# Right factors of a pairwise product copied by DMA instead of spread by TensorE, in an eight-core recommendation kernel

**Trace summary.** One profiled execution on the slowest core, in us unless ns is written; L12 is line 12 of the kernel. 1 busy time (PEld: TensorE's weight loads), 2 busy tenths in 40 slices (PEclk: granted clock), 3 DMA queues, 4 the chain that ended last, 5 costly groups with the idle time before them and its releaser, 6 DMA issues.

```text
span 208.1 us, 3112 instructions; the slowest of 8 cores (205.9 to 208.1 us)
## 1 busy us (share of the span) xinstructions
PE 196.4 (94%) x934; PEld 153.6 (74%) x934; DVE 135.9 (65%) x438; ACT 111.4 (54%) x359; POOL 132.1 (63%) x145
## 2 busy tenths in 40 slices
PE   5973999999999999999999999999999999999995
PEld 4853998655777677777777777777776778887993
DVE  2519957764956656767676767877777899775001
ACT  3520836425656566586656667726464575784012
POOL 3747661134859776979887697886847689883000
PEclk9997599999999999999999999999999999999999
DMA  5989400844400000000000000000000000000000
GB/s 114 260 218 300 138 0 2 254 167 170 164 0 0 2 3 2 0 0 0 5 0 0 0 0 2 0 3 0 0 0 0 8 0 0 0 0 0 3 0 0
DMA packets 3414, 9.45 MB, mean 45 GB/s; under 512 B 1099, under 2 KB 1484, under 8 KB 3398
## 3 DMA queue, kind: packets, MB, share of 16 engines
q1 hardware_dynamic: 2774, 8.87, 14.1%
q0 software_dynamic: 480, 0.12, 0.7%
q10 hardware_dynamic: 144, 0.26, 0.4%
HBM read 9.25 MB, written 0.00 MB: 44 GB/s over the span
## 4 chain that ended last, share of the span: by engine, by line
PE 81%; DVE 6%; ACT 4%; another core or an unknown queue 3%; issue 3%; DMA 2%; DVEq 0%
PE y_ps L901 16%; PE y_ps L893 16%; PE y_ps L898 16%; PE x_ps L867 11%; PE g_ps L780 5%; PE y_ps L1007 4%; PE g_ps L910 4%; PE g_ps L849 4%; ACT scaled L556 3%; DVE emb L641 2%; DMA ids_sb<-in_ids 2%; DVE scaled L630 1%; DVE acc L752 1%; DVE products L700 1%
## 5 line engine op out<-in xcount | busy, mean ns | idle before, releaser
L556 ACT ACTIVATE scaled<-y_ps,x_t 128x128 f32<-128x128 f32 x292 | 83.3, 368 | 56.1 <-PE y_ps L901 52.1
L752 DVE SCALAR_TENSOR_TENSOR acc<-y_ps,x_t,acc 128x128 f32<-128x128 f32 x300 | 84.5, 343 | 21.4 <-PE y_ps L901 20.4
L454 POOL TENSOR_TENSOR scaled<-scaled 128x512 f32<-128x512 f32 x57 | 73.3, 1285 | 36.8 <-ACT scaled L556 34.8
L893 PE MATMUL y_ps<-w_hi,x_hi 128*128 128x512 f32 (+1 forms) x160 | 72.8, 455 | 0.4 <-ACT x_hi L546 0.4
L901 PE MATMUL y_ps<-w_hi,x_lo 128*128 128x512 f32 (+1 forms) x160 | 62.6, 391 | 0.1
L898 PE MATMUL y_ps<-w_lo,x_hi 128*128 128x512 f32 (+1 forms) x160 | 62.3, 390 | 0.0
L893 PEld LDWEIGHTS y_ps<-w_hi,x_hi 128*128 128x128 f32 x160 | 30.1, 188 | 12.3 <-issue 3.5
L898 PEld LDWEIGHTS y_ps<-w_lo,x_hi 128*128 128x128 f32 x160 | 30.2, 189 | 10.3 <-issue 4.1
L901 PEld LDWEIGHTS y_ps<-w_hi,x_lo 128*128 128x128 f32 x160 | 30.1, 188 | 7.6 <-DVE x_lo L705 1.3
L867 PE MATMUL x_ps<-products,w_sb 117*128 117x512 f32 (+2 forms) x70 | 29.3, 510 | 0.0
L415 POOL DMA_INDIRECT emb<-in_tbl,ids_sb x15 | 15.0, 997 | 8.9 <-issue 3.5
(11 more groups left out here) (108 smaller groups left out, 157.8 us busy)
## 6 DMA issues: line engine op xcount, KB each, us to landing
w_sb<-in_w SPq DMA_DIRECT2D x3, 832.0 KB, 4.5
g_sb<-in_w SPq DMA_DIRECT2D x2, 768.0 KB
wt_sb<-in_wt SPq DMA_DIRECT2D x1, 768.0 KB, 4.9
w_sb<-in_tables SPq DMA_DIRECT2D x1, 640.0 KB
w_sb<-in_tables SPq DMA_DIRECT2D x1, 512.0 KB
g_sb<-in_w SPq DMA_DIRECT2D x1, 512.0 KB
wt_sb<-in_wt SPq DMA_DIRECT2D x1, 512.0 KB, 5.3
g_sb<-in_w SPq DMA_DIRECT2D x1, 448.0 KB
```

The source lines that it names most:

```text
L454: nc.gpsimd.tensor_tensor(total, total, scaled[:, k, n, :], ALU.add).then_inc(pool_step, 1)
L556: end = nc.scalar.activation(scaled[:, g % 2, i, m * H:(m + 1) * H], y_ps[:, (NBANK * g + n) % YRING, m * H:(m + 1) * H], ACT.Copy, scale= ...
L752: nc.vector.scalar_tensor_tensor(into, y, x, into, ALU.mult, ALU.add).then_inc(stepped, 1)
L893: mm(out, hi, w1_hi[:, cols], start=True, stop=False)
```

**Timings so far.**

| what | value |
|---|---|
| median of 3 runs (range) | 210.33 us (209.82 to 211.45) |
| profiled execution: its time, its slowest core's span | 209.91 us, 208.1 us |
| TensorE busy, 90 to 130 us | 39.99 of 40.00 us |
| VectorE / ScalarE / GpSimd busy, same stretch | 28.72 / 26.74 / 32.22 us |
| TensorE, VectorE busy, 130 to 170 us | 39.33, 32.80 of 40.00 us |
| granted TensorE clock, 36 to 200 us | 1.00 |
| product of 512 columns, right factor in PSUM (VectorE) | 675 ns |
| loads on the sync engine's queue at 35 to 42 us, issue to landing | 4.9 to 5.8 us |

**Reference program.**

```python
def _cin_layer(X0, Xi, W, b):            # X0 (1024, 39, 16), Xi (1024, Fi, 16), W (128, 39 * Fi)
    H = W.shape[0]
    F0_, Fi = (X0.shape[1], Xi.shape[1])
    Wr = W.reshape(H, F0_, Fi)
    return jnp.einsum('hjk,bjd,bkd->bhd', Wr, X0, Xi) + b[None, :, None]

e = jnp.stack([tbl_0[ids[:, 0]], ..., tbl_38[ids[:, 38]]], axis=1)
Xi, res = e, []
for W, b in ((W0, b0), (W1, b1), (W2, b2)):
    Xi = _cin_layer(e, Xi, W, b)
    res.append(Xi.sum(axis=2))
h = jnp.concatenate(res + [dense_ctx], axis=1)
h = jnp.maximum(h @ W_top1 + b_top1, 0.0)
h = jnp.maximum(h @ W_top2 + b_top2, 0.0)
y = h @ W_top3
```

**Patch.** From chunk 2 on (chunks are counted from 0; LAID_FROM = 2), the right factor of a set is no longer spread by a matmul. The sync engine copies it from the left factor in SBUF: three copies of 39 rows to a set, each a shifted window of the 117 rows, straight into the set's place in the products buffer, and VectorE multiplies it there in place. The copies of chunk 2 are issued ahead of the load of w2, the others behind it. In LATER each multiply is placed five or more banks ahead of its matmul, and the left factor of the next chunk is spread in the chunk's second group and not in its fourth; in SECOND it is spread at bank 4 and not at bank 7.

```diff
+LAID_FROM = 2
...
-SECOND = Plan({(0, 0): (2,), (0, 2): (3,), (0, 3): (4,), (0, 5): (5,), (0, 6): (6,), (0, 7): (LEFT,)},
+SECOND = Plan({(0, 0): (2,), (0, 2): (3,), (0, 3): (4,), (0, 4): (LEFT,), (0, 5): (5,), (0, 6): (6,)},
...
-LATER = Plan({(0, 3): (0,), (0, 7): (1,), (1, 3): (2,), (1, 7): (3,), (2, 3): (4,), (2, 7): (5,), (3, 3): (6,), (3, 7): (LEFT,)},
-             {(0, 3): (0,), (0, 7): (1,), (1, 3): (2,), (1, 7): (3,), (2, 3): (4,), (2, 7): (5,), (3, 3): (6,)},
+LATER = Plan({(1, 5): (LEFT,)},
+             {(0, 0): (0,), (0, 5): (1,), (1, 0): (2,), (1, 5): (3,), (2, 0): (4,), (2, 5): (5,), (3, 0): (6,)},
              {(0, 6): (0,), (1, 0): (1,), (1, 6): (2,), (2, 0): (3,), (2, 6): (4,), (3, 0): (5,), (3, 6): (6,)},
...
+            def lay_right(q):
+                sp.wait_ge(left_kept, q + 1)
+                for t in range(NT0):
+                    sp.wait_ge(products_used, NT0 * (q - 1) + t + 1)
+                    for i in range(ND):
+                        first = ND * t + i
+                        sp.dma_start(products[i * F:(i + 1) * F, t, 0:WIDTH[q]],
+                                     l0_left[first:first + F, q % 2, 0:WIDTH[q]]).then_inc(right_laid[t], 16)
+
+            lay_right(LAID_FROM)
             sp.wait_ge(looked_up, len(LOOKS))
...
+            for q in range(LAID_FROM + 1, Q):
+                lay_right(q)
...
-                act.wait_ge(spread_made, spread_to(q, LEFT))
+                act.wait_ge(left_made, q + 1)
...
             def multiply(q, t):
 
-                dve.wait_ge(spread_made, spread_to(q, t))
+                w = WIDTH[q]
+                if q >= LAID_FROM:
+                    dve.wait_ge(right_laid[t], 16 * ND * (q - LAID_FROM + 1))
+                    nc.vector.tensor_tensor(products[:, t, 0:w], l0_left[:, q % 2, 0:w], products[:, t, 0:w], ALU.mult).then_inc(products_made, 1)
+                    return
+                dve.wait_ge(spread_made, NT0 * q + t + 1)
```

More of the change, by code:

```diff
@@ L169, in lay_of @@
     return [g1 > g for _, g1 in LAYS].index(True)
-def spread_to(q, t=NT0 - 1):
-    return (NT0 + 1) * q + t + 2
 CONTRACT_AT = 0
@@ L339, in build @@
         bias_scaled = sem("bias_scaled")
+        left_made = sem("left_made")
         spread_made = sem("spread_made")
         left_kept = sem("left_kept")
+        right_laid = [sem(f"right_laid{t}") for t in range(NT0)]
         products_made = sem("products_made")
@@ L698, in multiply @@
                     dve.wait_ge(products_used, NT0 * (q - 1) + t + 1)
-                w = WIDTH[q]
                 nc.vector.tensor_tensor(products[:, t, 0:w], l0_left[:, q % 2, 0:w], spread_bank(q, t)[0:P0, 0:w], ALU.mult).then_inc(products_made, 1)
@@ L848, in spread @@
                 at, w = 128 * CHUNKS[q][0], WIDTH[q]
-                mm(spread_bank(q, t)[0:P0, 0:w], sel[:, 1 + t, :], xs[:, at:at + w], start=True, stop=True).then_inc(spread_made, 1)
+                mm(spread_bank(q, t)[0:P0, 0:w], sel[:, 1 + t, :], xs[:, at:at + w], start=True, stop=True
+                   ).then_inc(left_made if t == LEFT else spread_made, 1)
             def lay(k):
```

**Effect.** New time over old: 0.9685, so faster.

| | before | after |
|---|---|---|
| median (range) | 210.11 us (209.82 to 211.45) | 203.44 us (203.23 to 203.90) |
| ratio, 95% interval | | 0.9685 (0.9656 to 0.9714) |
| profiled execution, its slowest core's span | 209.91 us, 208.1 us (core 5) | 203.9 us, 202.1 us (core 7) |
| first matmul of group 1 to the contraction at the start of group 13, TensorE | 166.16 - 51.30 = 114.86 us | 160.12 - 52.03 = 108.09 us |

The kernel became 6.67 us faster. The last line of the table is the stretch in which chunks 2 to 4 are made, on TensorE alone and free of what differs at the start from run to run: it became 6.77 us shorter, so the whole gain lies in it.

A forecast was written before the change was run, and what follows sets the result against it. TensorE was taken to set the pace in groups 1 to 12. Gains of 3.2, 1.3, 1.6 and 0.3 us make 6.4 us; 210.3 - 6.4 + 0.4 = 204.3 us, range 202.3 to 206.6 us.

The forecast's parts named there:

- The step of a spread: TensorE, groups 1 to 12: fourteen spreads of 512 columns at 0.23 us give 3.2 us, seven of 384 at 0.18 give 1.3.
- The waits after the contraction: Bank shared with the contraction: spread 0.32 us late, layer-1 matmul 0.09 more; 0.4 us in each of chunk 4's four groups, 1.6.
- A wait of x0's relaying: Group 1: a similar wait of x0's relaying at the shared bank may give 0.3 us.
- 0.4 us taken off for new waits in groups 9 to 12: VectorE was busy for 82% already in groups 9 to 12; as groups shorten, new waits there cost 0.4 us.
- The products keep VectorE about as long (675 ns): VectorE's products, now from copied factors, were to take about as long as the 675 ns before.
- The copies arrive in time: Chunk 2's left factor ready near 45 us, landings 4.9 to 5.8 us, first set near 51 us, later ones every 4.7.
- The slower outcome: Late copies hold up in-order VectorE: seven sets 1.5 us late lose 10.5 us, end 214.4 us; slower by over 1%: 0.04.

**Why the prediction was right, and where it was not.**

The main cause of the 6.67 us (210.11 to 203.44 us) is time on TensorE, which paces groups 1 to 12, the stretch in which chunks 2 to 4 are made. The change takes 21 spread matmuls out of its queue, and with them the waits at the one PSUM bank that the spreads shared with the contraction and with x0's relaying. With the same 21 matmuls put back into the changed kernel at places where the bank was free, written and never read, it took 207.95 us: their own steps are worth 4.5 us. At their old places, where some of them wait for ScalarE to read the contraction, it took 209.62 us: 1.7 us more.

- **The step of a spread, 0.23 us at 512 columns and 0.18 us at 384, in sum 4.5 us.** Right: from the first matmul of group 1 to the contraction in group 13 the unread spreads at free places added 4.52 us. The step from start to start is the cost; the recorded 0.39 us of one spread would have given 8 us.
- **The waits after the contraction, 0.4 us in each of four groups, 1.6 us.** Right: the old places cost 1.67 us more than the free ones over the same stretch.
- **A wait of x0's relaying, worth 0.3 us.** This term of the sum was too small. There are two relayings, in groups 1 and 2, each behind a spread whose product VectorE had still to read from the bank, and they lost 0.45 and 0.61 us, 1.06 us together. With just the two spreads ahead of them put back, the kernel took 204.90 us and that stretch grew by 1.49 us, 2 x 0.23 for the spreads and the rest for the two waits. The idle time that the timeline writes beside them, 0.19 and 0.36 us, hides half, as recorded ends of matmuls reach into the wait. The forecast was 204.3 us, a gain of 6.0 us, and the measured gain was 6.67 us: these 0.76 us cover the difference. The rest of the way to 203.44 us is the start of the sum, 210.33 us from three runs, where four give 210.11 us.
- **0.4 us taken off for new waits in groups 9 to 12, where VectorE was nearly full.** This step failed, and its size came out by luck. Those groups gave 2.95 us, all that was reckoned for them without the deduction (1.3 + 1.6). What was lost, 0.41 us, comes from the earlier place of the left factor's spread, which the sum left out. Before, it stood at the end of groups 4 and 8, behind the last sum of a chunk's products. From that sum to the matmul that needs the chunk's low part 3.6 us passed before and after, so the spread cost nothing there; in groups 2 and 6 it costs its step, 0.23 and 0.18 us. VectorE's load is not the reason: with every set spread by TensorE again and only the left factors earlier, that matmul came just as late (0.58 us behind the one ahead of it, against 0.35 and 0.41 us before the change). The copies wait for the left factor, so its earlier place goes with them; whether it could stand later was not tried.
- **The products keep VectorE about as long (675 ns).** Wrong: with both factors in SBUF a product took 550 to 1757 ns, 1018 ns on average, because it and GpSimd's additions hold each other up. VectorE's busy time over groups 9 to 12 rose from 29.86 to 32.13 us. It moved the end by nothing that shows: TensorE's terms alone add up to the 6.77 us by which the stretch became shorter. That VectorE's time is free was not tested by itself; it rests on this sum.
- **The copies arrive in time.** Right: no product waited for one. The first set was issued at 45.6 us and multiplied at 54.1 us, and w2's load, issued from 62 us on in place of 43 us, was still far ahead of its use at 186 us. The slower outcome, each of chunk 2's sets 1.5 us late, did not come about.

Putting things earlier was no cause of the gain. With all sets spread by TensorE and the left factors at their earlier places, the kernel took 211.32 us, 1.3 us more than before: 0.41 us are the left factors' own steps, and 0.39 and 0.46 us are waits of their spreads for VectorE at the shared bank. The copies take the right factors out of that bank, and these waits with them; the 0.41 us stay. Nor do the earlier products bring the time: with them, the copies and the earlier left factors in place, and only the 21 spreads back at their old places, the kernel took 209.62 us.

**What to carry to other kernels.**

Where one engine paces a stretch, price an instruction taken from it by the step from its start to the next one's start, and then look at everything else that uses its buffer: here the waits that went with the spreads at a shared PSUM bank were worth 2.7 us beside 4.5 us of matmuls. Read such a wait from the starts of the rows around it and compare with a place that has no wait, since the idle time in the row can be half of it. Before an instruction on that engine is moved earlier, look whether it stood in the shadow of a wait: the left factor's spread cost nothing at its old place and 0.23 or 0.18 us at its new one. A reordering that comes with a change has to be tried without the rest before it gets the credit.

**What the runs showed of the hardware.**

A VectorE product with both factors in SBUF and a GpSimd addition block each other; the page's groups after and the two engines' timeline in group 2 (products had 675 ns for 512 columns from PSUM, GpSimd's 128x256 addition 736 ns on average before):

```profile
L467 POOL TENSOR_TENSOR scaled<-scaled 128x512 f32<-128x512 f32 x57 | 76.3, 1339 | 24.3 <-ACT scaled L569 19.8
L710 DVE TENSOR_TENSOR products<-l_left,products 117x512 f32<-117x512 f32 (+1 forms) x21 | 21.4, 1018 | 0.0
```

```profile
61.92 1.73 DVE L710 TENSOR_TENSOR products<-l_left,products 117x512 f32<-117x512 f32 x1
...
61.83 1.27 POOL L467 TENSOR_TENSOR scaled<-scaled 128x512 f32<-128x512 f32 x1 [0.96 <-ACT scaled L569]
63.18 1.06 POOL L471 TENSOR_TENSOR scaled<-scaled 128x256 f32<-128x256 f32 x1
```

The product starts 0.09 us after the addition, and ends at 63.65 us, 0.55 us after the addition's end at 63.10 us; the next addition takes 1.06 us in place of 0.74 us. The product at 67.78 us, which began 0.27 us ahead of the next additions (68.05 us), took 0.68 us.

The Trainium skill, page "SBUF — State Buffer", section "Who interferes with whom", states that a VectorE instruction with two SBUF inputs contends with a GpSimd instruction that reads SBUF, and that the order of issue decides who blocks. This case's trace agrees: the product that came second took 1.73 us, of which 1.18 us lie under the addition, and the addition that came behind it took 1.06 us.

The copies are not what lengthens the products. From 130 to 166 us the DMA share was 0.00, and products of 384 columns still took 0.97 to 1.36 us, while those at 107.82 and 113.68 us, with copies under way (DMA share 0.27 and 0.28 in the 2 us around them), took 0.68 us each. The same section of the Trainium skill states that DMA does not contend with a compute engine, which these rows bear out.

A copy of 39 rows of 2 KB within SBUF held the sync queue for 743 ns, against 0.42 to 0.43 us for the small loads; the 21 copies of chunk 2 kept it for 16.63 us.
